# Weighted mean of embeddings: one matrix product per chunk over all 512 rows, four ring blocks, other turned products, no pass of jumps

**Profiler page.** The page is one execution under the profiler, slowest core; times in us unless marked ns, Lnnn a source line. Parts: engine busy times, 40 slices in busy tenths (PEclk is TensorE's granted clock), DMA queues, the critical chain, the costliest instruction groups (busy, mean ns, idle before and its releaser), DMA issues.

```text
span 77.5 us, 1358 instructions
## 1 busy us (share of the span) xinstructions
PE 49.9 (64%) x520; PEld 30.1 (39%) x520; DVE 41.1 (53%) x43; ACT 1.7 (2%) x2; POOL 37.1 (48%) x39
## 2 busy tenths in 40 slices
PE   0005199947649393939495766849393999889930
PEld 0001155615235261606162524334251653388720
DVE  4030191927548391919283756657382978970050
ACT  6000000000000000000000000000000000100000
POOL 6100192937548292929384756648392976000000
PEclk9999999999999999999999999999999999999999
DMA  0999999979999999999999999999999999999202
GB/s 17 337 428 435 408 421 435 456 264 385 428 406 421 442 435 414 421 435 449 399 428 421 442 428 414 421 442 442 414 416 421 417 396 397 386 396 282 77 0 68
DMA packets 4231, 28.97 MB, mean 374 GB/s; under 512 B 477, under 2 KB 901, under 8 KB 2437
## 3 DMA queue, kind: packets, MB, share of 16 engines
q1 hardware_dynamic: 4084, 28.87, 91.4%
q10 hardware_dynamic: 144, 0.07, 0.3%
HBM read 28.80 MB, written 0.13 MB: 373 GB/s over the span
## 4 chain that ended last, share of the span: by engine, by line
DMA 62%; SPq 18%; PE 13%; issue 2%; DVE 1%; DVEq 0%
DMA ring<-packed_dram 45%; DMA tail<-packed_dram 17%; SPq L133 13%; PE products L147 11%; SPq L129 3%; PE by_row L156 2%; SPq L121 1%; SPq L125 1%; SPq L119 1%; DVE result L262 0%; DVE scale L257 0%; DVE positive L249 0%; DVE inverse L251 0%; SPq L122 0%; DVEq L256 0%
## 5 line engine op out<-in xcount | busy, mean ns | idle before, releaser
L147 PE MATMUL products<-ring 128*64 128x256 f32 x288 | 35.1, 395 | 15.4 <-DMA ring<-packed_dram 15.4
L284 POOL TENSOR_TENSOR pool_acc<-ring,pool_acc 128x512 f32<-128x512 f32 x24 | 30.6, 1276 | 25.3 <-DMA ring<-packed_dram 24.4
L219 DVE TENSOR_TENSOR lane_acc<-ring,lane_acc 128x1024 f32<-128x1024 f32 x24 | 29.5, 1229 | 23.8 <-DMA ring<-packed_dram 23.4
L147 PEld LDWEIGHTS products<-ring 128*64 128x64 f32 x288 | 20.2, 141 | 30.6 <-DMA ring<-packed_dram 21.1
L219 DVE TENSOR_TENSOR lane_acc<-shrinking,lane_acc 128x1024 f32<-128x1024 f32 (+1 forms) x7 | 7.5, 1076 | 2.5 <-DMA shrinking<-packed_dram 2.4
L147 PE MATMUL products<-shrinking 128*64 128x256 f32 x64 | 7.7, 385 | 1.5 <-DMA shrinking<-packed_dram 1.5
L284 POOL TENSOR_TENSOR pool_acc<-shrinking,pool_acc 128x512 f32<-128x512 f32 x4 | 5.1, 1277 | 2.7 <-DMA shrinking<-packed_dram 2.6
L147 PEld LDWEIGHTS products<-shrinking 128*64 128x64 f32 x64 | 4.2, 136 | 5.0 <-DMA shrinking<-packed_dram 3.2
L147 PE MATMUL products<-head 128*64 128x256 f32 x4 | 1.1, 657 | 6.8 <-issue 6.8
L156 PE MATMUL by_row<-tail 128*64 128x65 f32 x128 | 4.9, 226 | 0.3
L156 PEld LDWEIGHTS by_row<-tail 128*64 128x64 f32 x128 | 4.2, 137 | 0.8 <-DMA tail<-packed_dram 0.6
(11 more groups left out here) (16 smaller groups left out, 4.5 us busy)
## 6 DMA issues: line engine op xcount, KB each, us to landing
ring<-packed_dram SPq DMA_DIRECT2D x12, 1728.0 KB, 9.4
tail<-packed_dram SPq DMA_DIRECT2D x8, 288.0 KB, 17.8
shrinking<-packed_dram SPq DMA_DIRECT2D x1, 1728.0 KB, 13.0
shrinking<-packed_dram SPq DMA_DIRECT2D x1, 1152.0 KB, 15.3
shrinking<-packed_dram SPq DMA_DIRECT2D x1, 864.0 KB, 17.0
shrinking<-packed_dram SPq DMA_DIRECT2D x1, 576.0 KB, 18.0
head<-packed_dram SPq DMA_DIRECT2D x1, 288.0 KB, 3.2
shrinking<-packed_dram SPq DMA_DIRECT2D x1, 288.0 KB, 18.3
```

The lines of the kernel that those rows point to most:

```text
L147: mm = nc.tensor.matmul(products[DIM * t:DIM * (t + 1), 0:TILE_ROWS], chunk[:, 0:DIM], chunk[:, first:first + TILE_ROWS], start=start, sto ...
L219: nc.vector.tensor_tensor(lane_acc[:, 0:lanes, :], chunks, lane_acc[:, 0:lanes, :], ALU.add).then_inc(vector_added, 1)
L284: nc.gpsimd.tensor_tensor(pool_acc[:, :], chunk, pool_acc[:, :], ALU.add).then_inc(pool_added, 1)
```

**Starting point.**

| | before |
|---|---|
| median of 3 runs | 79.09 us (78.74 to 79.12) |
| the profiled execution's own time | 79.32 us |
| its span | 77.5 us |
| PE busy | 49.9 us (64%) |
| PEld busy | 30.1 us (39%) |
| DVE busy | 41.1 us (53%) |
| POOL busy | 37.1 us (48%) |
| moved in | 28.8 MB, 373 GB/s over the span |

**Task.**

```python
# r_inputs (512, 12500), embeddings (12500, 64), all float32
out = jnp.matmul(inputs, embeddings)
s = jnp.sum(inputs, axis=-1, keepdims=True)
out = jnp.where(s > 0, out / s, jnp.zeros_like(out))
```

**Patch.** Each chunk's embeddings are held in one half of the array, the halves alternating from chunk to chunk, and all 512 rows stream through it. `products` then has two partial sums, one per half, and the turning is a product with two stacked identities that adds them, row group by row group, after a copy in two halves. Both accumulators are cleared by VectorE at the start in place of the start flags. The ring has four slots and three rounds in place of three and four. TensorE's two passes, with the first that jumps over everything, are gone.

```diff
-SLOTS = 3
-ROUNDS = 4
+SLOTS = 4
+ROUNDS = 3
...
-        turned_in = sb("turned_in", [P, TILE_ROWS])
+        turned_in = sb("turned_in", [P, ROWS])
...
-            def multiply(chunk, start=False, stop=False):
-
-                for t in range(TILES):
-                    first = DIM + TILE_ROWS * t
-                    mm = nc.tensor.matmul(products[DIM * t:DIM * (t + 1), 0:TILE_ROWS], chunk[:, 0:DIM],
-                                          chunk[:, first:first + TILE_ROWS], start=start, stop=stop)
-                return mm
...
+            def multiply(chunk, tile):
+
+                return nc.tensor.matmul(products[DIM * tile:DIM * (tile + 1), :], chunk[:, 0:DIM], chunk[:, DIM:],
+                                        start=False, stop=False, skip_group_check=True)
+
+            def add_by_row(half, held, streamed, first=0):
...
-            def turn_products():
-                pe.wait_ge(identity_step, 1 + TILES)
-                pe.wait_ge(products_copied, 1)
-                for t in range(TILES):
-                    lanes = slice(DIM * t, DIM * (t + 1))
-                    for h in range(TILE_GROUPS):
-                        nc.tensor.matmul(groups[:, t, h, 1:], turned_in[lanes, P * h:P * (h + 1)], identity[lanes, :],
-                                         is_transpose=True, start=(h == 0), stop=False, skip_group_check=True)
-                pe.wait_ge(ones_set, 2)
...
-            with pe.Fori(0, 2) as run:
-                with pe.If(run > 0):
-                    ring_and_shrinking()
-                with pe.If(run > 0):
-                    turn_products()
-                    add_tail(0, 5)
-                    add_lane_sums()
-                    add_tail(5, 6)
-                with pe.If(run > 0):
-                    add_tail(6, TAIL)
-                    add_rest()
...
+            pe.wait_ge(products_cleared, 1)
+            pe.wait_ge(head_loaded, 16)
+            multiply(head, 1)
+            with pe.Fori(0, ROUNDS) as r:
+                for s in range(SLOTS):
+                    pe.wait_ge(slot_loaded[s], (r + 1) * 16)
+                    for c in range(CHUNKS):
+                        mm = multiply(ring[:, s, c, :], c % TILES)
+                    mm.then_inc(slot_used[s], 1)
+            for i, n in enumerate(SHRINKING):
+                pe.wait_ge(shrinking_loaded[i], 16)
+                for c in range(n):
+                    mm = multiply(block_chunk(i, c), (FIRST_SHRUNK[i] + c) % TILES)
+            mm.then_inc(products_done, 1)
+
+            pe.wait_ge(by_row_cleared, 1)
+            pe.wait_ge(identity_step, 1 + TILES)
+            for half in range(TILES):
+                pe.wait_ge(products_copied, 1 + half)
+                add_by_row(half, turned_in, identity[:, :], first=1)
+            pe.wait_ge(ones_set, 2)
+            add_tail(0, 5)
+            pe.wait_ge(lanes_summed, 2)
+            for half in range(TILES):
+                add_by_row(half, lane_sum, tail[:, 0, 0:1])
+            add_tail(5, TAIL)
+            for half in range(TILES):
+                pe.wait_ge(rest_loaded[half], 16)
+                add_by_row(half, rest[0:REST, 1 + DIM:], rest[0:REST, 0:1 + DIM]).then_inc(half_done, 1)
...
+            nc.vector.memset(products[:, :], 0.0).then_inc(products_cleared, 1)
             nc.vector.memset(lane_acc[:, :, :], 0.0).then_inc(sums_cleared, 1)
+            nc.vector.memset(by_row[:, :, 0:TILE_GROUPS * (DIM + 1)], 0.0).then_inc(by_row_cleared, 1)
...
             act.wait_ge(products_done, 1)
-            nc.scalar.copy(turned_in[:, :], products[:, 0:TILE_ROWS]).then_inc(products_copied, 1)
+            for half in range(TILES):
+                rows = slice(TILE_ROWS * half, TILE_ROWS * (half + 1))
+                nc.scalar.copy(turned_in[:, rows], products[:, rows]).then_inc(products_copied, 1)
```

More of the change, by code:

```diff
@@ L91, in weighted_mean_kernel @@
         slot_used = [sem(f"slot_used{s}") for s in range(SLOTS)]
+        products_cleared = sem("products_cleared")
+        by_row_cleared = sem("by_row_cleared")
         sums_cleared = sem("sums_cleared")
@@ L142, in _ @@
         def _(pe):
-            def multiply(chunk, start=False, stop=False):
-                for t in range(TILES):
-                    first = DIM + TILE_ROWS * t
-                    mm = nc.tensor.matmul(products[DIM * t:DIM * (t + 1), 0:TILE_ROWS], chunk[:, 0:DIM],
-                                          chunk[:, first:first + TILE_ROWS], start=start, stop=stop)
-                return mm
-            def add_by_row(half, held, streamed, width, stop=False):
+            def multiply(chunk, tile):
+                return nc.tensor.matmul(products[DIM * tile:DIM * (tile + 1), :], chunk[:, 0:DIM], chunk[:, DIM:],
+                                        start=False, stop=False, skip_group_check=True)
+            def add_by_row(half, held, streamed, first=0):
                 for h in range(TILE_GROUPS):
@@ L155, in add_by_row @@
                         rows = P * (TILE_GROUPS * half + h) + DIM * t
-                        mm = nc.tensor.matmul(groups[DIM * t:DIM * (t + 1), half, h, 0:width],
-                                              held[:, rows:rows + DIM], streamed, start=False, stop=stop,
+                        mm = nc.tensor.matmul(groups[DIM * t:DIM * (t + 1), half, h, first:first + streamed.shape[1]],
+                                              held[:, rows:rows + DIM], streamed, start=False, stop=False,
                                               skip_group_check=True)
                 return mm
[L161 to L174, removed]
-            def turn_products():
-                pe.wait_ge(identity_step, 1 + TILES)
-                pe.wait_ge(products_copied, 1)
-                for t in range(TILES):
-                    lanes = slice(DIM * t, DIM * (t + 1))
-                    for h in range(TILE_GROUPS):
-                        nc.tensor.matmul(groups[:, t, h, 1:], turned_in[lanes, P * h:P * (h + 1)], identity[lanes, :],
-                                         is_transpose=True, start=(h == 0), stop=False, skip_group_check=True)
-                pe.wait_ge(ones_set, 2)
             def add_tail(first, last):
@@ L189, in add_tail @@
                     for half in range(TILES):
[L190 to L201, removed]
@@ L204, in _ @@
-            with pe.Fori(0, 2) as run:
-                with pe.If(run > 0):
-                    ring_and_shrinking()
-                with pe.If(run > 0):
-                    turn_products()
-                    add_tail(0, 5)
-                    add_lane_sums()
-                    add_tail(5, 6)
-                with pe.If(run > 0):
-                    add_tail(6, TAIL)
-                    add_rest()
+                        add_by_row(half, tail[:, c, 1 + DIM:], tail[:, c, 0:1 + DIM])
```

**After the run.** The edit cost 0.82% of the run time.

The changed kernel takes 79.86 us (median of 20 runs, 79.04 to 82.28) against 79.18 us of the kernel before in the same runs: ratio 1.0082, 95% interval 1.0054 to 1.0109. It is slower by 0.8%, where 0.6% faster was forecast. The profiled execution is one of the longer ones: 80.60 us, span 78.7 us against 77.5, with a mean granted clock of 0.965 where the twenty executions lie between 0.962 and 0.998. So its trace shows a larger loss than the median does.

A forecast was written before the change was run, and what follows sets the result against it. The input stream was taken to set the pace, a ring block about every 4.13 us, so fewer weight loads there gain nothing. Sum: 79.09 - 0.54 + 0.2, about 78.7 us, range 77.9 to 80.4.

The forecast's parts named there:

- strongest way to slower: Tail: without the pass of jumps a code fetch pauses TensorE, 2.7 us, up to 81.4 us; chance of slower 0.32.
- what the early pass showed: Program start: VectorE takes the head at 4.01 us, TensorE at 6.75, waiting for nothing in the profile; 2.7 us.
- the shorter program and the long ring phase: Whole program and ring: these may hide the code-fetch pause; no size given.
- the two long gaps between ring blocks: Ring, second to fourth block: gaps of 4.28 and 4.54 us against 4.14 later; four blocks issued up front return 0.54 us.
- 0.8 us of delay: Before the tail's products: longer last chunk 0.4, second copy 0.37, sixteen records 0.25, less perhaps 0.2 for fewer weight loads.
- 0.63 of gaps: Gaps of the tail's products, 0.20, 0.15 and 0.28 us, absorb 0.63 of the delay, so 0.2 us stays.

The follow-up runs named there:

- a program of 105 products: Changed kernel, still without passes, 24 matrix products fewer: turned products, four tail chunks and row sums hold 128 rows in one product; 80.26 us, ratio 1.0150.

**Why the prediction was wrong.**

**Main cause.** The change took away TensorE's pass of jumps (the first pass of its program's loop, in which every part is skipped), and with it the early fetch of code. In the changed kernel 16 KB of code came at 70.7 us, and TensorE stood still for 2.23 us in the tail; the records behind it ran at granted clock 0.50 and cost 0.92 us more in the profiled execution. With the passes put back the pause went, and the time fell from 79.86 us (1.0082 of the kernel before in the same runs) to 79.06 (1.0020); the intervals of these two overlap. With the passes still absent and only eight small idle products ahead of the program, the pause went as well, and the time was 78.76 us (0.9983, interval 0.9951 to 1.0014), clear of the changed kernel's 1.0054 to 1.0109. This run shows that the pause hangs on the place in the program, not on the work of the tail. That the packet is the code which TensorE lacked is inferred: the packet moves with edits of TensorE's program, and a program of 105 products, which ends ahead of the place of the pause, got such a packet at 70.9 us and did not stop.

**The step that failed.** The prediction named this pause as its strongest way to slower (2.7 us, what the early pass showed), but in its sum the pause stood at nothing: the shorter program and the long ring phase might hide it. Nothing in the rows bore that out. A shorter program is not a short one, and the runs show that the place in the program decides: eight products ahead of it moved the packet from 70.7 to 64.9 us. Code is also not fetched only when TensorE reaches it, as the prediction said; that packet came some 6 us ahead. Why the changed kernel's came so late stays open. The price was near, 2.23 us in place of 2.7, or 3.15 with the slow clock behind the idle stretch, which was left out; that the 2.7 us of the early pass were the same kind of pause no run shows.

**The stream gained more than was said in the trace, and less in the time.** The forecast was 0.54 us, from the two long gaps between ring blocks. Four slots alone, in the kernel before, did close exactly these (8.28 us from the second block to the fourth, in place of 8.82). But they took 79.11 us, ratio 1.0028 (0.9990 to 1.0066): no gain, as some 0.4 us more went outside the span. In the changed kernel the first block came 1.18 us earlier as well. The packets of code near 3.4 and 9.3 us no longer stand in the stream at its start: without the pass the first block came at 8.0 to 8.8 us in five kernels, with it at 9.4 to 9.7 in three. The turned products therefore begin 1.26 us earlier than before, at 66.82 us in place of 68.08. Even with the pause gone, a clear gain over the kernel before is not shown: 0.9983, interval 0.9951 to 1.0014, with the eight products.

**The new turned products cost nothing.** 0.8 us of delay less 0.63 of gaps was forecast, 0.2 us in all. With four slots and the passes in both, the new products took 79.06 us and the old ones 79.11. The copies and the longer chunk did delay the turned products, by 0.35 us (68.17 against 67.82), but the tail took that up whole: VectorE's first look came at 73.62 and 73.69 us.

**The sum in the profiled execution.** VectorE's first look moves from 74.27 to 75.42 us, by 1.15. The turned products begin 1.26 us earlier; pause and slow clock add 2.23 + 0.92 = 3.15; and the tail's work without them takes 5.45 us (measured with the passes put back) against the 6.19 of before, 0.74 less, as there is less waiting in it: -1.26 + 3.15 - 0.74 = 1.15.

The Trainium skill, Runtime: NRT & Kernel Launch, section "Instruction fetch mechanics", says that code is refilled in 16 KiB blocks over a DMA queue of the sequencer's own, the next page while the current one runs, and that crossing a boundary is mostly hidden. The trace agrees on the block (a 16 KB packet on an instruction queue) and, with the packet at 64.9 us, on asking ahead. Of six such packets that came after 70 us in the traces of the five kernels without the pass, five passed without a pause; the one at 70.7 us was not hidden and cost 2.23 us in the tail.

**What to carry to other kernels.**

Read the instruction queue's packets by time before you touch anything that steers an engine's code. A pause put down to "issue" in mid-sequence, with a code packet beside it, is a sign of code that came late; a packet alone is not, as the program of 105 products shows. Test it by moving the program a few instructions, with the work left as it is. What a fetch costs depends on where it falls: 1.1 us of the stream while that set the pace, 2.23 us and a lower clock when the code was missing in the engine's last work, and nothing visible when it came after the stream and was not yet needed. What a change gains by dropping an early fetch, it can pay back at the end. And before you shorten a program by wider products, price one: a tail in which TensorE hardly waits pays for every longer record in full.

**What the runs showed of the hardware that was not expected.**

- With 40 small products ahead, one 16 KB packet of code on one transfer engine (about 1.1 us of it) delayed the later blocks of a stream that is spread over all 16: two blocks stood 5.24 us apart where 4.14 is usual, and the next came 4.14 us after, so nothing was caught up.
- Eight more products ahead of the program moved the packet by 5.8 us, from 70.7 to 64.9 us.
- A packet of code at 70.9 us, in a program of 105 products, came while TensorE was busy for all of 70.9 to 72.1 us at granted clock 1.00: the transfer itself stops nothing.
- After 2.23 us without work in the changed kernel's tail TensorE's granted clock was 0.50; sixteen records of the rest took 0.64 us at 1.00, and fifteen took 1.18 at 0.50. In the ring of the kernel before without its pass it was 0.50 after 2.98 us without work.
- float32 products that hold 128 columns take nearly twice the time of those that hold 64 in two halves of the array: 3.74 us for 32 records against 2.53 for 80 that do five quarters of that work, 1.85 times for the same work.
- Four slots in the kernel before left the time as it was: 2.15 to 2.27 us of each run lay outside the span, in place of 1.74 to 1.85. No row shows where that goes.
